# A gated cross-attention block and its feed-forward part on one core: TensorE turns the identity while the first loads are under way, and the joined edits that go with it

### Which function is being tuned?

```python
x = x + tanh(g_xattn[0]) * xattn(layernorm(x), ctx, Wq, Wkv, Wo, null_kv, ...)
x = x + tanh(g_ffn[0]) * ffn(layernorm(x), Wm, Wp, Wc1, Wc2)

# xattn: 16 heads of 64, 77 context keys and one null key for each head
q = layer_norm(x) @ Wq;  k, v = split(layer_norm(context) @ Wkv)
q = l2_normalize(q) * q_scale;  k = l2_normalize(k) * k_scale
out = softmax(8 * q k^T) v @ Wo;  return layer_norm(out)

# ffn: up to three steps of h = relu(xc @ Wm^T) * active; x_new = h @ Wp^T,
# a top-1024 mask of 3072 features after each step; it stops
# as soon as a mask brings too little that is new
```

### What was edited?

The changed kernel joins several edits. In the words of its functions:

- **Turning the identity.** `keep_busy(n)` issues n transposes of the identity into PSUM bank 0, which nothing reads: 36 before `turn_parameters`, 4 before and 4 after `context_turn`.
- **Context first.** DVE's `context_norm` (the context alone) comes ahead of the norms of the first four tiles, ACT instead of DVE writes `cz` and `cT`, and on TensorE `keys(0)` moves ahead of `turn_x(0)` and `keys(1)` ahead of `turn_x(1)`. POOL zeroes `VB` in four parts, after `nbx_ready`.
- **Folding interleaved.** Pieces of A and VW alternate on TensorE, ACT and DVE; `turn_x(2)` and `turn_x(3)` stand between them; VW uses banks 2 and 3 alone.
- **One wide matmul.** VW's high and low parts lie side by side in one tensor. `attend` multiplies the high probabilities with both in one matmul of 512 columns, the low ones with the high part in one of 256. ACT copies the second half of the bank, and DVE's new `add_halves` adds the first half to it.
- **Wm split elsewhere.** Wm's parts take the place of the rows' parts (`o_xn`), `wm_high` moves to t = 4 and 6, `wm_low` to POOL in quarters at t = 6 and 7; `wp_low` is cut in four. `ffn_in(0)` is shared out between t = 7 and 8.
- **End.** `project(8)` moves ahead of the last eight hidden tiles, a seventh hidden tile ahead of `turn_ffn_in(3)`, `count(0)` and `count(1)` between halves of a projection, and SP waits for its stores after the flag's branch.

```diff
@@ TensorE, attend
                 if s and g == 0:
-                    pe.wait_ge(o_copied, s)
+                    pe.wait_ge(o_added, s)
...
                 for m in range(*PG[g]):
-                    mm = three(ps[:, BV, 0:D], ph[:, m, :], pl[:, m, :], VWh[b][:, m, :], VWl[b][:, m, :],
-                               m == 0, m == KT - 1)
+                    pe.matmul(ps[:, BV, :], ph[:, m, :], VW[b][:, m, :, :].rearrange("p a c -> p (a c)"),
+                              start=m == 0, stop=False)
+                    mm = pe.matmul(ps[:, BV, 0:D], pl[:, m, :], VWh[b][:, m, :], start=False, stop=m == KT - 1)
@@ TensorE, start
+            def keep_busy(n):
+
+                for _ in range(n):
+                    pe.transpose(ps[:, 0, 0:P], ident[:, :], ident[:, :])
+
             pe.wait_ge(consts, 1)
+            keep_busy(36)
             turn_parameters()
+            keep_busy(4)
             context_turn()
+            keep_busy(4)
+            keys(0)
             turn_x(0)
-            keys(0)
+            keys(1)
             turn_x(1)
-            keys(1)
             values()
@@ TensorE, folding
-                    pe.wait_ge(squared, 5)
-                elif n == 2:
-                    pe.wait_ge(a_lo, 9)
-                elif n == 3:
-                    pe.wait_ge(a_lo, 10)
-                elif n >= 4:
-                    pe.wait_ge(vw_lo, n - 3)
+                    pe.wait_ge(squared, 3)
+                elif n >= 2:
+                    pe.wait_ge(vw_lo, n - 1)
@@ TensorE, end
-            for j in range(6):
+            for j in range(7):
                 hidden_tile(2 * FT + j)
             turn_ffn_in(3, t)
-            for j in range(6, FT):
+            for j in range(7, FT):
                 hidden_tile(2 * FT + j)
+            project(8)
...
-            project(9, (0,))
+            project(10, (0,))
             candidates()
-            project(9, (1,))
-            project(10)
+            project(10, (1,))
             project(11)
+            project(12, (0,))
             count(0)
-            project(12)
+            project(12, (1,))
             project(13)
+            project(14, (0,))
             count(1)
-            project(14)
+            project(14, (1,))
@@ POOL
-            pool.memset(VB[:, :, :, :], 0.0).then_inc(zeroed, 1)
+            pool.wait_ge(nbx_ready, 1)
+            for i in range(0, PAIRS, 2):
+                pool.memset(VB[:, i:i + 2, :, :], 0.0).then_inc(zeroed, 1)
...
+            def wm_low(h):
+                pool.wait_ge(wm_hi, h + 1)
+                pool.wait_ge(pe_scores, 3 * (6 + 2 * h))
+                for w in quarters(ITER):
+                    pool.tensor_tensor(Wml[:, h, w], wm_raw[:, h, w], Wmh[:, h, w].bitcast(F32),
+                                       ALU.subtract).then_inc(wm_lo, 1)
@@ DVE
+            def add_halves(s):
+                dve.wait_ge(o_copied, s + 1)
+                dve.tensor_tensor(ob[:, s % 2, :], ps[:, BV, 0:D], ob[:, s % 2, :], ALU.add).then_inc(o_added, 1)
...
+            context_norm()
+            first_stats(0, 2)
+            parameters()
+            first_stats(2, CT)
             first_norm()
-            context()
-            parameters()
-            context_turned()
             xn_whole(0)
@@ SP
-            sp.wait_ge(y_last, 16)
-            for c in range(CH):
-                sp.wait_ge(y_out[c], 16)
             sp.wait_ge(flag_ready, 1)
             go = sp.value_load(flag[0:1, 0:1])
...
+            sp.wait_ge(y_last, 16)
+            for c in range(CH):
+                sp.wait_ge(y_out[c], 16)
```

More of the change, by code:

```diff
@@ L826, in _ @@
             squares(2)
-            first_z(1)
             for n in range(3):
                 a_high(n)
+            first_z(1, 0, 2)
             squares(3)
+            a_high(3)
+            values_out(0)
+            first_z(1, 2, 4)
+            for n in range(4, 7):
+                a_high(n)
+            values_out(1)
+            a_high(7)
+            xn_high(2)
+            a_high(8)
+            values_out(2)
+            query_norms(0)
+            a_high(9)
+            xn_high(3)
+            a_high(10)
+            a_high(11)
             for n in range(3, 6):
[L832 to L835, removed]
+                values_out(n)
             squares(4)
-            for n in range(6, 12):
-                a_high(n)
+            values_out(6)
+            values_out(7)
             squares(5)
             norm_x(4)
-            for n in range(len(VWJ)):
-                values_out(n)
+            values_out(8)
+            values_out(9)
             squares(6)
@@ L972, in first_norm @@
                 dve.wait_ge(ctx_dma, 16)
                 for b in range(B):
-                    put(dve.bn_stats(st_x[0:J, b, :], cx[:, b, :]))
+                    (put if b < B - 1 else do)(dve.bn_stats(st_x[0:J, b, :], cx[:, b, :]))
+                for b in range(B):
+                    (put if b < B - 1 else do)(dve.bn_aggr(mv_x[0:J, b, :], st_x[0:J, b, :]))
+                do(dve.tensor_scalar(vr_x[0:J, 0, 0:B], mv_x[0:J, 0:B, 1], LN_EPS, None, ALU.add))
+                rsqrt(dve, do, rs_all[0:J, 0:B], vr_x[0:J, 0, 0:B], vr_x[0:J, 1, 0:B])
@@ L1003, in later_norm @@
                                          ALU.mult, ALU.mult).then_inc(nbx_ready, 1)
-            def context():
-                for b in range(B):
-                    dve.tensor_scalar(cz[:, b, :], cx[:, b, :], rs_all[0:J, b:b + 1], nb_all[0:J, b:b + 1],
-                                      ALU.mult, ALU.add).then_inc(cz_ready, 1)
             def xn_whole(c):
@@ L1258, in _ @@
                     query_norms(NORMS[t])
+                if t != TPB:
+                    add_halves(t - 1)
                 if t < TPB:
@@ L1294, in _ @@
                 hidden_low(2 * FT + j)
+            hidden_low(2 * FT + 6)
             xc_low(3)
-            for j in range(6, FT):
-                hidden_low(2 * FT + j)
+            hidden_low(2 * FT + 7)
+            add_ffn(8)
             for j in range(FT):
```

177 lines of the change are left out of this document (99 added, 78 removed).

### Where does the old version spend its time?

How to read it: one execution, slowest core, us unless ns; L and a number is a source line. 1 busy time by engine, 2 the same in 40 slices (tenths; PEclk the granted TensorE clock), 3 DMA queues, 4 the chain that set the end, 5 groups by cost and what they waited for, 6 DMA issues and landing times.

```text
span 356.2 us, 5269 instructions
## 1 busy us (share of the span) xinstructions
PE 326.3 (92%) x2016; PEld 291.1 (82%) x2016; DVE 230.4 (65%) x512; ACT 163.9 (46%) x330; POOL 104.2 (29%) x99
## 2 busy tenths in 40 slices
PE   0499928999999999999899999999999999999995
PEld 0248826888899999999798889999999997887795
DVE  2847961645676887887798886566676564631760
ACT  3456752542545444544664743434347325630411
POOL 8230004000432445443325554322432522000121
PEclk9999996999999999999999999999999999999998
DMA  5990000005000000000000000000000015000011
GB/s 162 391 326 2 2 1 0 2 0 203 35 0 2 0 1 2 3 0 0 3 0 3 0 2 0 2 0 2 0 2 1 3 36 172 0 0 2 0 61 63
DMA packets 9652, 13.18 MB, mean 37 GB/s; under 512 B 955, under 2 KB 8537, under 8 KB 9561
## 3 DMA queue, kind: packets, MB, share of 16 engines
q1 hardware_dynamic: 9265, 12.81, 10.8%
q10 hardware_dynamic: 296, 0.01, 0.0%
q0 software_dynamic: 64, 0.01, 0.0%
HBM read 10.72 MB, written 2.10 MB: 36 GB/s over the span
## 4 chain that ended last, share of the span: by engine, by line
PE 75%; DVE 14%; ACT 5%; issue 2%; DMA 2%; POOL 2%; SPq 0%; POOLq 0%; DVEq 0%; ACTq 0%
PE ps L1348 20%; PE ps L1349 19%; PE ps L1350 19%; PE ps L1538 4%; PE ps L1488 4%; PE ps L1421 3%; DMA resid<-in_x_dram 2%; PE ps L1695 2%; DVE small L1021 1%; PE ps L1466 1%; DVE Wml L1161 1%; PE ps L1435 1%; DVE small L993 1%; DVE E L1049 1%; DVE small L1070 1%
## 5 line engine op out<-in xcount | busy, mean ns | idle before, releaser
L567 POOL TENSOR_TENSOR E<-E,small 128x1248 f32<-128x1248 f32 x16 | 36.4, 2275 | 54.5 <-DVE small L1058 54.5
L1348 PE MATMUL ps<-VWh,ph 128*128 128x256 f32 x160 | 46.7, 292 | 2.3 <-DVE pl L1096 2.1
L1350 PE MATMUL ps<-VWh,pl 128*128 128x256 f32 x160 | 45.2, 283 | 0.0
L1349 PE MATMUL ps<-VWl,ph 128*128 128x256 f32 x160 | 45.2, 283 | 0.0
L772 ACT ACTIVATE ph<-ps 128x512 fp32r<-128x512 f32 (+1 forms) x48 | 23.5, 524 | 46.8 <-PE ps L1538 46.8
L1348 PEld LDWEIGHTS ps<-VWh,ph 128*128 128x128 f32 x160 | 30.5, 190 | 4.8 <-issue 4.0
L1096 DVE TENSOR_TENSOR pl<-ps,ph 128x512 fp32r<-128x512 f32 (+1 forms) x48 | 27.1, 592 | 10.9 <-ACT ph L772 10.9
L1348 PE MATMUL ps<-Ah,xnh 128*128 128x390 f32 (+1 forms) x96 | 33.9, 354 | 0.0
L1349 PE MATMUL ps<-Al,xnh 128*128 128x390 f32 (+1 forms) x96 | 33.8, 352 | 0.0
L1350 PE MATMUL ps<-Ah,xnl 128*128 128x390 f32 (+1 forms) x96 | 33.8, 352 | 0.0
L1348 PE MATMUL ps<-Wqh,xnh 128*128 128x512 f32 x64 | 27.6, 431 | 6.5 <-DVE xf L1016 6.4
(11 more groups left out here) (192 smaller groups left out, 820.8 us busy)
## 6 DMA issues: line engine op xcount, KB each, us to landing
resid<-in_x_dram SPq DMA_DIRECT2D x4, 512.0 KB, 7.9
Wkv_s<-in_L_xattn_Wkv_dram SPq DMA_DIRECT2D x2, 1024.0 KB, 9.5
out_dram<-yo SPq DMA_DIRECT2D x3, 512.0 KB, 4.3
wq_raw<-in_L_xattn_Wq_dram SPq DMA_DIRECT2D x1, 1024.0 KB, 9.5
wqT<-in_L_xattn_WqT_dram SPq DMA_DIRECT2D x1, 1024.0 KB, 14.4
Wo_s<-in_L_xattn_Wo_dram SPq DMA_DIRECT2D x1, 1024.0 KB, 15.8
wp_raw<-in_L_ffn_Wp_dram SPq DMA_DIRECT2D x1, 1024.0 KB, 5.8
wm_raw<-in_L_ffn_Wm_dram SPq DMA_DIRECT2D x1, 1024.0 KB, 7.9
```

The source lines that it names most:

```text
L567: pool.tensor_tensor(E[:, t % 2, 0:PACK].rearrange("p (h j) -> p h j", h=HEADS), E[:, t % 2, 0:PACK].rearrange("p (h j) -> p h j", h=HEADS ...
L1348: pe.matmul(dst, lh, rh, start=first, stop=False)
L1349: pe.matmul(dst, lh, rl, start=False, stop=False)
L1350: return pe.matmul(dst, ll, rh, start=False, stop=last)
```

### How long did it take before?

| what | value |
|---|---|
| median of 3 runs | 357.89 us (357.85 to 358.18) |
| the profiled execution, its own time | 358.0 us |
| its span in the trace | 356.2 us |
| PE busy in the span | 326.3 us (92%) |
| DVE, ACT, POOL busy | 230.4, 163.9, 104.2 us |
| granted TensorE clock, mean | 0.988 |

### What did the forecast say?

TensorE was taken to bound the loop, but not the start or folding, where it rests. Terms of -2.0, -10.0, -1.2, -2.0, -0.4 and -0.4 sum to -16.0, giving 341.9 us; range 338 to 347.5.

### Faster or slower?

The kernel now needs 5.0% less time.

The changed kernel takes **340.11 us** (median of 4 runs, 339.96 to 340.23) against 357.97 before on the same chip: a ratio of 0.950, 95% interval 0.948 to 0.952. Its profiled execution has a span of 338.2 us, 18.0 less than before. One execution of a later run, the fourth with a part of `VB` made by reading, took 834.69 us for a reason that no trace shows, and is left out of every figure.

| stretch | before | after | difference | forecast |
|---|---|---|---|---|
| to the first query | 29.05 | 23.56 | -5.5 | -3.1 |
| to the end of `queries(3)` | 43.65 | 39.20 | -4.45 | -2.0 |
| folding, to the scores of tile 0 | 41.55 | 31.08 | -10.5 | -10.0 |
| loop, scores of tile 0 to `turn_probs(15)` | 198.35 | 196.25 | -2.1 | -3.2 |
| end, to the issue of the last store | 70.01 | 69.28 | -0.7 | -0.4 |

What follows compares the result with a forecast made beforehand.

Steps and rivals of the forecast that it cites:

- The bound and the greatest term: TensorE bounds the loop but rests 8.1 us in folding; interleaving A and VW pieces there gives -10.0 us.
- The start: Up to the end of `queries(3)`: first query at about 26.0 instead of 29.05, 1.1 us given back, -2.0 us in all.
- I therefore let the two `Wql` (2.4 us) and the memsets take turns: At the start, DVE's `Wql` and POOL's zeroing of `VB` alternate, so POOL reaches `xn_low(0)` at 21.0.
- rival 2: At the start, POOL and DVE do not take turns over `VB`: first query at 23.7, total 339.7 us; chance 0.12.
- The next step: After the first query, DVE's later key chain gives back 1.1 us; `queries(2)` starts 7.8 us behind the first query.
- The named part: At the start, if identity transposes raise TensorE's clock, `keys(0)` costs 3.43 us instead of 5.66.
- rival 1: At the start, the transposes leave the clock low: `keys(0)` takes 5.66 us, costing 1.1, total 343.0 us; chance 0.25.
- The wide matmul: In `attend`, 512 plus 256 columns take 0.352 us instead of 0.36 for three of 256: -1.2 us over 160 steps.
- Wm on POOL: In the loop, moving Wm's low part from DVE to POOL at t = 6 and 7 removes low-probability waits: -2.0 us.
- The end: Final stage: `z` and `add_ffn(8)` waits go, `count(0)` waits 0.7, `project(11)` perhaps 0.2: -0.4 us; hidden flag another -0.4.
- Rivals 3 and 4: Folding stalls elsewhere, 347 us, chance 0.15; `attend` waits for DVE's add in the loop, 358.5 and more, chance 0.03.
- the two signs of being wrong: Scores of tile 0 starting before 70 or after 78, or a loop tile not getting shorter by about 0.1 us.

### Why was the prediction right, and where it was wrong?

- **The bound and the greatest term** held. The folding is the greatest part, -10.5 for -10.0, by the mechanism named: no rest, clock at full, and the one late piece of VW costs 0.6 for the 0.5 counted. Done alone it gives 10 us.
- **The start was mis-sized, by one step**: "I therefore let the two `Wql` (2.4 us) and the memsets take turns". They do not; POOL is at `xn_low(0)` at 18.17 instead of 21.0 and the first query at 23.56, as rival 2 had it (23.7). The 0.96 us step of the earlier trace rows was evidence for another kind of instruction, not for a subtraction with two SBUF operands beside a memset, and the `Wql` of 1.70 us stood beside a subtraction of POOL's, which reads; beside POOL's sum that same subtraction did wait, for 3.6 us. The next step held: 1.1 us were to be given back, 1.05 were (5.5 - 4.45), and `queries(2)` starts 7.95 us behind the first query (31.51 - 23.56), for 7.8. So the whole start is -4.45 for -2.0, just beyond the end of -4.2. By the forecast's own sign, a first query before 24.5, it is rival 2 that happened.
- **The named part** did what the forecast took: the transposes raise the clock by themselves, and rival 1 falls. They bring 2.1 us alone and 0.9 to 1.5 with the rest, for the 1.1 us worked out for rival 1. That this holds in every execution is not so: in the trace with Wm's quarters behind the addition at t = 6, 7 and 8, Wkv came late, the clock fell behind the transposes, and the keys were nearly as slow as without them. That the 1.7 us pause of the kernel before left the clock up was no ground for a rule on pauses.
- **The wide matmul** was sized at -1.2 and measures -0.75 where Wm's quarters take nothing back; in the change itself it brings nothing. A step is 0.348 us for the 0.352 taken, but only every second tile gains the 0.10 us that was to show in each. The others gain 0.01 to 0.02, as their last steps wait for DVE's low probabilities, a wait that the forecast left out.
- **Wm on POOL** was the other step that failed, -2.0 against about -0.9. "so two tiles of 11.3 hold it" counted POOL's own time. It left out what a reading POOL does to DVE's small steps beside it: the old wait of 2.1 us went, and a new one of 1.2 came one step further on.
- **The end** is -0.7 for -0.4: the 0.7 us at `count(0)` is there, the 0.2 us at `project(11)` is not. (By the forecast's own numbers, 6.6 less 5.8, the first was to be 0.8.) The last store's flight hid 0.2 us of the flag, for 0.4.
- **Rivals 3 and 4** did not happen: no wait in the folding exceeds 0.6 us, and no `attend` waited for `add_halves` by the trace.

The total, 340.11 for 341.9, is nearer than its terms: the start gave 2.45 us more than forecast, the loop 1.1 less. That the two misses partly cancel is luck, and the total lies nearer to rival 2's 339.7 than to the forecast. Of the two signs of being wrong, the scores of tile 0 at 70.28 stay just inside the bound of 70, and the shorter tile of the loop is there only in every second one.

### What carries over to other kernels?

When two engines seem to hold each other up, read which kinds of instruction met, whether each reads or only writes, and when the long one ended; a price from one pair does not carry to another. Moving work to an engine with free time is not free if its reads make a short step on the loaded engine wait: put it where that engine does nothing that the path hangs on, but early enough for its reader (behind the addition, by t = 7, not t = 8). Idle TensorE time ahead of real work can be spent on transposes of the identity, and pays only as far as the next real wait hangs on TensorE, and as the work behind the transposes comes before the clock falls again: after 0.70 us of waiting for Wkv it was still up in the change's trace, after 1.50 us in another it was not.

### What did the runs show of the hardware that was not expected?

- Transposes of the identity alone took TensorE from its lower to its upper level; their pace went from 5 to 7 to 11 a microsecond. The granted clock reads 1.00 in all these windows, so at the very start the level is to be read from the pace. After 1.50 us of waiting behind the same transposes one trace shows the clock at 0.50 and keys of 5.23 us instead of 3.63.
- A DVE step on 2 columns takes 0.16 us with POOL idle and 0.66 beside POOL's subtractions, ending as each of them ends. A subtraction of 1024 columns waited 3.6 us for one POOL instruction that reads, and not at all for memsets.
- POOL's sum of 1648 columns took 3.69 us, where 2.28 us for 1248 columns had suggested 3.0.
